# Third attention with its own context buffer; quantised layer with x*sigmoid(x) on ScalarE

## The edit

In the attention, the context probabilities get a buffer `l2_cprob` of their own, so that GpSimd's sums hold that buffer and no longer a self buffer. Group 1 of each unit is copied by ScalarE, which leaves VectorE one group of four. The layer-norm moments of the batch after next, their application and the transpose move to other units. In the quantised layer the gate function is one ScalarE step (`Silu`) where it was `Tanh` and a VectorE product, and ScalarE multiplies rows by their factor and adds the rounding constant, once for input rows and once for hidden rows.

```diff
+        l2_cprob = attn_region.take([P, NQ, BANK])
...
                 context_sums(b, 0)
+                if b + 2 < B:
+                    ln_gpsimd(pool, b + 2 + 4 * B)
                 if b + 1 < B:
                     prepare(b + 1)
-                if b + 2 < B:
-                    ln_gpsimd(pool, b + 2 + 4 * B)
                 context_sums(b, 1)
...  (TensorE)
+            turn(1)
             for u in range(B * BU):
...
-                    if g == 1 and v == 0 and b + 1 < B:
-                        turn(b + 1)
...
+                if v == BU - 1 and b + 2 < B:
+                    turn(b + 2)
...  (ScalarE)
+                evac(NQ * u + 1)
                 if u + 1 < B * BU:
                     exps(u + 1, 0)
                 if b + 1 < B:
-                    if v == 0:
-                        turn_evac(act, turns, xT)
                     if v == BU - 1:
                         values_out(b + 1)
                 evac(NQ * u + 2)
                 if u + 1 < B * BU:
                     exps(u + 1, 1)
+                if v == BU - 1 and b + 2 < B:
+                    turn_evac(act, turns, xT)
...  (VectorE)
-                    if u >= 2 and (u - 2) % TU == SELF:
-                        dve.wait_ge(s_csum, 2 * ((u - 2) // TU + 1))
+                    if u >= TU and k == SELF:
+                        dve.wait_ge(s_csum, 2 * (u // TU))
...
-                    if v == BU - 2:
+                    if v == TU:
                         ln_moments(dve, st, b + 2)
-                    if v == BU - 1:
+                    if v == TU + 2:
                         dve.wait_ge(s_ln_rstd, 4 * B + b + 3)
                         ln_apply(dve, b + 2, b + 2 + 25)
...
-                evac(NQ * u + 1)
...  (quantised layer, TensorE)
-                        pe.wait_ge(s_gated, NT + b * TB + j + 1)
+                        pe.wait_ge(s_act, NT + b * TB + j)
...  (ScalarE)
+            act.activation(w_sum[:, 0:1], w_sum[:, 0:1], ACT.Silu)
...
+                for j in range(TB):
+                    act.activation(f2_xs[:, j, :], f2_xs[:, j, :], ACT.Copy, scale=row_q[:, j:j + 1], bias=ROUND).then_inc(s_x_scaled, 1)
...
-                act.activation(f2_act[:, j, :], gate_ps[:, 0:I2], ACT.Tanh, scale=row_half[:, j:j + 1]).then_inc(s_act, 1)
+                act.activation(f2_act[:, j, :], gate_ps[:, 0:I2], ACT.Silu, scale=row_unit[:, j:j + 1]).then_inc(s_act, 1)
...
+                act.wait_ge(s_h_factor, b * TB + j + 1)
+                act.activation(f2_hs[:, j, :], f2_hs[:, j, :], ACT.Copy, scale=hrow_q[:, j:j + 1], bias=ROUND).then_inc(s_h_scaled, 1)
                 act.wait_ge(s_h_scaled, b * TB + j + 1)
                 act.activation(f2_hq[:, j, :], f2_hs[:, j, :], ACT.Copy, bias=-ROUND).then_inc(s_hq, 1)
...
+            act.activation(w_sum[:, 1:2], w_sum[:, 1:2], ACT.Exp)
...  (VectorE)
-                for j in range(TB):
-                    ins = dve.tensor_scalar(f2_xs[:, j, :], f2_xs[:, j, :], row_q[:, j:j + 1], ROUND, ALU.mult, ALU.add)
...
-                dve.scalar_tensor_tensor(out=h, in0=h, scalar=1.0, in1=gate_ps[:, 0:I2], op0=ALU.add, op1=ALU.mult)\
-                   .then_inc(s_gated, 1)
...
-                dve.tensor_scalar(h, h, q1, ROUND, ALU.mult, ALU.add).then_inc(s_h_scaled, 1)
```

More of the change, by code:

```diff
@@ L1777, in context_sums @@
                         pool.wait_ge(s_csum, 2 * (TB * b + j) + r)
-                    part = l2_prob[:, u % 2, :, r * HQ * SK:(r + 1) * HQ * SK].rearrange("p g (h k) -> p g h k", k=SK)
+                    part = l2_cprob[:, :, r * HQ * SK:(r + 1) * HQ * SK].rearrange("p g (h k) -> p g h k", k=SK)
                     width = SK // 2
@@ L1866, in scores, with out_waited @@
                 ins.then_inc(s_score, 1)
+            def out_waited(n):
+                if n % NQ == NQ - 1:
+                    pe.wait_ge(s_pt_b, n // NQ + 1)
+                else:
+                    pe.wait_ge(s_pt, TURN0 + (NQ - 1) * (n // NQ) + n % NQ + 1)
             def turn_probs(u, g):
@@ L1871, in turn_probs @@
                 if n >= 2:
[L1872 to L1875, removed]
+                    out_waited(n - 2)
+                probs = l2_prob[:, u % 2, :, :] if u % TU < SELF else l2_cprob
                 for t in range(BANK // P):
-                    ins = pe.transpose(l2_pt_ps[n % 2][:, t * P:(t + 1) * P], l2_prob[:, u % 2, t, g * P:(g + 1) * P], ident[:, :])
+                    ins = pe.transpose(l2_pt_ps[n % 2][:, t * P:(t + 1) * P], probs[:, t, g * P:(g + 1) * P], ident[:, :])
                 ins.then_inc((s_ptT, s_ptT_b)[n % 2], 1)
@@ L1884, in weigh @@
                 b, j, k = u // BU, u % BU // TU, u % TU
[L1885 to L1888, removed]
+                out_waited(n)
                 if k == 0 and t == 0:
@@ L1989, in exps @@
                 else:
-                    ps = l2_prob[:, u % 2, :, r * HQ * SK:(r + 1) * HQ * SK]
+                    ps = l2_cprob[:, :, r * HQ * SK:(r + 1) * HQ * SK]
                     ins = act.activation(ps, ps, ACT.Exp)
@@ L1994, in evac @@
             def evac(n):
-                act.wait_ge(s_ptT, TURN0 + n // 2 + 1)
+                if n % 2 == 0:
+                    act.wait_ge(s_ptT, TURN0 + n // 2 + 1)
+                else:
+                    act.wait_ge(s_ptT_b, n // 2 + 1)
                 if n >= NQ:
                     act.wait_ge(s_pv, PV0 + n - NQ + 1)
-                act.activation(flat(l2_probT[:, n % NQ, :, :]), l2_pt_ps[0], ACT.Copy).then_inc(s_pt, 1)
+                act.activation(flat(l2_probT[:, n % NQ, :, :]), l2_pt_ps[n % 2], ACT.Copy).then_inc(s_pt, 1)
             def products_out(b, j):
@@ L2070, in shift @@
                     st.done(dve.tensor_reduce(top_of, ps, AX, ALU.max))
-                    dve.tensor_tensor(heads(l2_prob[:, u % 2, :, :]), ps, top_of.unsqueeze(3).to_broadcast([P, NQ, HQ, SK]),
+                    dve.tensor_tensor(heads(l2_cprob), ps, top_of.unsqueeze(3).to_broadcast([P, NQ, HQ, SK]),
                                       ALU.subtract).then_inc(s_shift, 1)
@@ L2192, in flamingo @@
         row_q = scratch.take([P, TB])
-        row_half = scratch.take([P, TB])
-        row_sq = scratch.take([P, TB])
+        row_unit = scratch.take([P, TB])
         hrow_ss = scratch.take([P, TB])
@@ L2241, in flamingo @@
         s_hn = sem("hidden_times_norm")
+        s_x_factor = sem("row_rounding_factor_ready")
+        s_h_factor = sem("hidden_factor_ready")
         s_h_scaled = sem("hidden_scaled_and_rounded")
@@ L2469, in whole_rows @@
             def whole_rows(b):
-                act.wait_ge(s_x_scaled, b + 1)
+                act.wait_ge(s_x_factor, b + 1)
                 act.wait_ge(s_turned, turns.now())
+                for j in range(TB):
+                    act.activation(f2_xs[:, j, :], f2_xs[:, j, :], ACT.Copy, scale=row_q[:, j:j + 1], bias=ROUND).then_inc(s_x_scaled, 1)
+                act.wait_ge(s_x_scaled, TB * b + TB)
                 act.activation(flat(f2_xq), flat(f2_xs), ACT.Copy, bias=-ROUND).then_inc(s_xq, 1)
@@ L2527, in l2_ffn_vector @@
         def l2_ffn_vector(dve, st):
-            st.mark(dve.tensor_scalar(unit_x, w_mean[:, 0:1], 0.5 / 127.0, None, ALU.mult))
+            st.mark(dve.tensor_scalar(unit_x, w_mean[:, 0:1], 1.0 / 127.0, None, ALU.mult))
             st.done(dve.tensor_scalar(unit_h, w_mean[:, 1:2], 1.0 / 127.0, gates[:, 5:6], ALU.mult, ALU.mult))
@@ L2558, in rows_scaled @@
                 st.done(dve.reciprocal(row_q, row_top))
-                st.done(dve.scalar_tensor_tensor(out=row_q, in0=row_q, scalar=127.0, in1=row_s, op0=ALU.mult, op1=ALU.mult))
-                for j in range(TB):
-                    ins = dve.tensor_scalar(f2_xs[:, j, :], f2_xs[:, j, :], row_q[:, j:j + 1], ROUND, ALU.mult, ALU.add)
-                ins.then_inc(s_x_scaled, 1)
+                dve.scalar_tensor_tensor(out=row_q, in0=row_q, scalar=127.0, in1=row_s, op0=ALU.mult, op1=ALU.mult).then_inc(s_x_factor, 1)
             def row_factors(b):
@@ L2566, in row_factors @@
                     dve.wait_ge(s_act, b * TB + NT)
-                st.done(dve.tensor_scalar(row_half, row_top, unit_x, None, ALU.mult))
-                st.done(dve.scalar_tensor_tensor(out=row_sq, in0=row_half, scalar=2.0, in1=row_half, op0=ALU.mult, op1=ALU.mult))
+                    dve.wait_ge(s_h2, b * TB + 1)
+                st.done(dve.tensor_scalar(row_unit, row_top, unit_x, None, ALU.mult))
                 dve.engine_nop().then_inc(s_factors, 1)
@@ L2573, in hidden @@
                 dve.wait_ge(s_act, b * TB + (NT + j + 1))
-                dve.scalar_tensor_tensor(out=h, in0=h, scalar=1.0, in1=gate_ps[:, 0:I2], op0=ALU.add, op1=ALU.mult)\
-                   .then_inc(s_gated, 1)
-                dve.wait_ge(s_gated, NT + b * TB + j + 2)
                 dve.wait_ge(s_up, b * TB + (NT + j + 1))
-                dve.scalar_tensor_tensor(out=h, in0=h, scalar=row_sq[:, j:j + 1], in1=up_ps[:, 0:I2],
```

(4 more changed lines are left out.)

## What the kernel has to compute

```python
# attention: 32 heads of 8, a mask, and a second softmax over the context of 64 tokens
w = softmax(q @ k.T * inv_sqrt_d + attention_mask)          # per head, 256 x 256
attn_output = w @ v
a_scores = tanh(gate) * softmax(q @ a_k.T * inv_sqrt_d)     # per head, 256 x 64
attn_output = attn_output + a_scores @ a_v
# quantised layer
def bit_linear(x, w, g):
    xn = rms_norm(x, g)
    xq = activation_quant(xn)     # round(xn * 127 / max|xn|), per row
    wq = weight_quant(w)          # -1, 0 or 1 times a scale
    return xq @ wq.T
y = bit_linear(x, gate_w, gate_norm_w)
gate, up = jnp.split(y, 2, axis=-1)            # 704 each
h = gate * jax.nn.sigmoid(gate) * up
return bit_linear(h, down_w, down_norm_w)
```

## Baseline

| what | value |
|---|---|
| time, median of 3 (range) | 1077.6 us (1076.48 to 1078.52) |
| the profiled execution's own time | 1067.29 us |
| its span | 1065.5 us, granted TensorE clock 0.865 |
| busy: PE, VectorE, ScalarE, GpSimd | 787.9, 663.7, 379.8, 311.7 us |
| attention, exponentials (L1988, ScalarE) | 256 of 497 ns |
| attention, PSUM copies by ScalarE (L1998) | 80 of 581 ns |
| attention, PSUM copies by VectorE (L2078) | 80 of 688 ns |
| chain of waits, share by engine | PE 44%, VectorE 26%, issue 12%, GpSimd 6%, ScalarE 6% |

### Its profile

How to read it: one execution, slowest core, us unless ns; L and a number is a source line. 1 busy time by engine, 2 the same in 40 slices (tenths; PEclk the granted TensorE clock), 3 DMA queues, 4 the chain that set the end, 5 groups by cost and what they waited for, 6 DMA issues and landing times.

```text
span 1065.5 us, 15352 instructions
## 1 busy us (share of the span) xinstructions
PE 787.9 (74%) x5375; PEld 547.5 (51%) x5378; DVE 663.7 (62%) x1758; ACT 379.8 (36%) x923; POOL 311.7 (29%) x375
## 2 busy tenths in 40 slices
PE   7898899988998397867897998988963443255570
PEld 4674455566887286744454554554531222154460
DVE  3554776656886553256687887988859875812221
ACT  2342234331222022114675676668823331011110
POOL 1401000012331054255134323341132221067762
PEclk9999999998999589879898999999966565568876
DMA  8400000000000559842000000000048002034446
GB/s 332 131 1 1 0 1 1 1 1 1 1 1 30 183 180 291 251 155 69 2 6 7 2 12 1 2 2 2 2 175 354 0 1 79 5 78 80 80 70 148
DMA packets 30856, 72.85 MB, mean 68 GB/s; under 512 B 6807, under 2 KB 17752, under 8 KB 29405
## 3 DMA queue, kind: packets, MB, share of 16 engines
q1 hardware_dynamic: 22332, 56.67, 15.0%
q0 software_dynamic: 8448, 15.21, 7.6%
HBM read 57.69 MB, written 14.17 MB: 67 GB/s over the span
## 4 chain that ended last, share of the span: by engine, by line
PE 44%; DVE 26%; issue 12%; POOL 6%; ACT 6%; DMA 5%; SPq 1%; DVEq 0%; POOLq 0%; ACTq 0%
DVE attn_region L2060 4%; PE psum L712 4%; PE psum L1384 4%; PE psum L1834 3%; PE psum L1877 2%; PE psum L743 2%; PE psum L1121 2%; PE psum L1860 2%; POOL scratch L1782 2%; DMA ffn_region<-in_f_experts_dram 2%; PE psum L1061 2%; PE psum L1393 2%; ACT attn_region L1988 1%; PE psum L362 1%; DMA l_sums<-ffn_region,scratch 1%
## 5 line engine op out<-in xcount | busy, mean ns | idle before, releaser
L1988 ACT ACTIVATE attn_region<-attn_region 128x256 f32<-128x256 f32 x256 | 126.8, 497 | 35.2 <-DVE attn_region L2065 35.0
L1877 PE MATMUL psum<-ident,attn_region 128*128 128x128 f32 x640 | 106.7, 291 | 19.3 <-DVE scratch L2078 12.0
L2060 DVE CUSTOM_DVE_ANT_0 attn_region<-psum,attn_region 128x256 f32<-128x256 f32 x256 | 93.0, 419 | 35.7 <-PE psum L1860 30.1
L1877 PEld LDWEIGHTS psum<-ident,attn_region 128*128 128x128 f32 x640 | 69.3, 144 | 72.6 <-issue 58.4
L1434 DVE SCALAR_TENSOR_TENSOR scratch<-scratch,psum 128x256 f32<-128x256 f32 x36 | 15.2, 421 | 130.9 <-ACT scratch L1421 130.9
L201 POOL TENSOR_TENSOR ln_rstd<-ln_mv,minus_half 128x2 f32<-128x2 f32 x20 | 14.3, 713 | 227.3 <-DVE ln_mv L185 227.2
L712 PE MATMUL psum<-ffn_region,xT 128*128 128x512 f32 x128 | 61.7, 620 | 0.0
L2078 DVE COPY scratch<-psum 128x512 f32<-128x512 f32 x80 | 55.0, 688 | 6.9 <-PE psum L1877 6.4
L1782 POOL TENSOR_TENSOR scratch<-attn_region 128x512 f32<-128x512 f32 x16 | 20.3, 1271 | 131.0 <-ACT attn_region L1991 129.8
L2787 POOL DMA_INDIRECT l_sums<-ffn_region,scratch x32 | 50.6, 1580 | 26.4 <-DVE ffn_region L2912 19.5
L1898 PE MATMUL psum<-scratch,attn_region 128*32 128x128 f32 x1024 | 55.1, 287 | 0.9 <-ACT scratch L2004 0.9
(11 more groups left out here) (389 smaller groups left out, 1853.0 us busy)
## 6 DMA issues: line engine op xcount, KB each, us to landing
ffn_region<-in_f_experts_dram SPq DMA_DIRECT2D x33, 384.0 KB, 5.5
attn_region<-in_f_experts_dram SPq DMA_DIRECT2D x4, 3072.0 KB, 20.4
l_expert_rows<-prob SPq DMA_DIRECT2D x16, 256.0 KB, 4.4
ffn_region<-in_f_w_dram SPq DMA_DIRECT2D x1, 2048.0 KB, 11.4
attn_region<-in_l_wo_dram SPq DMA_DIRECT2D x1, 2048.0 KB, 20.0
attn_region<-in_l_w_dram SPq DMA_DIRECT2D x1, 1536.0 KB, 6.9
ffn_region<-in_f_gate_dram SPq DMA_DIRECT2D x1, 1408.0 KB, 6.6
attn_region<-in_l_w_dram SPq DMA_DIRECT2D x4, 256.0 KB, 5.0
```

Source lines behind the costliest of these rows:

```text
L1877: ins = pe.transpose(l2_pt_ps[n % 2][:, t * P:(t + 1) * P], l2_prob[:, u % 2, t, g * P:(g + 1) * P], ident[:, :])
L1988: ins = act.activation(ps, ps, ACT.Exp, bias=l2_neg[:, u % 2, r, g:g + 1], accum_out=l2_sum[:, j, h:h + 1])
L2060: st.mark(dve.tensor_tensor_reduce(out=l2_prob[:, u % 2, g, r * S:(r + 1) * S], in0=l2_sc[g][:, r * S:(r + 1) * S], in1=l2_mask[:, b % 2, ...
```

## A guess before measuring

The prediction took TensorE as nearly the bound in the attention and VectorE as the bound in the quantised layer. 7 + 12 = 19 us off 1077.6 gave 1058.5 us, range 1047 to 1068.

## Measured

Run time went down by 2.8%.

The kernel after takes 1048.54 us (median of 4, 1042.37 to 1052.08) beside 1078.06 us before (median of 4, 1076.48 to 1079.88): ratio 0.972, 95% interval 0.9671 to 0.9768, some 29.5 us less. The profiled executions differ by 26.1 us of span, 1065.5 against 1039.4. Medians are over all executions of a kernel, ratios and intervals leave out those that ran in a slower state, so the two can differ by some tenths of a per cent.

What follows compares the result with a forecast made beforehand.

Steps and rivals of the forecast that it cites:

- both of its terms: Third attention: 7 us in all from the batch boundaries; quantised layer: 12 us in all from work taken off VectorE.
- the two stages: The third attention, about 495 to 786 us of the profiled span, and the quantised layer, about 787 to 905 us.
- the sum of 19 us: Whole kernel: 7 us from the attention plus 12 us from the quantised layer, taken off 1077.6 us.
- 7 us for the attention: Third attention: about 2 to 3 us per batch boundary from own buffer, earlier moments and earlier transpose.
- 12 us for the quantised layer: Quantised layer: 4.4 us a batch off VectorE, less 1 us, so 3.4 us a batch; first batch gains little.
- TensorE's work stays, so little of it is time: Third attention: moving 40 copies relieves VectorE of 27 us, loads ScalarE with 23 us, but saves little time.
- The boundary term: Attention's batch boundaries: VectorE's 1.65 us idle for GpSimd's sums is removed; about 2 to 3 us each, 7 in all.
- VectorE was called the bound of every batch: Quantised layer: VectorE taken as the bound, 22.16 of 26 us per batch, with ScalarE only 8.46.
- the 1.2 us a batch: Quantised layer: two hidden scalings of 0.59 us each leave VectorE per batch, part of the 4.4 us.
- The way to slower: Sigmoid step sharing no function table: 40 reloads, 32 us, about 1090 us; slower by over 0.2% given 0.07.

## Review

### Why the forecast's direction held and both of its terms were off

**The main cause.** 19.7 of the profiled execution's 26.1 us come from the third attention, where TensorE's idle time between the first and the last scores fell from 35.6 to 20.8 us. Its waits that end on VectorE fell from 25.3 to 7.7 us, and its waits for ScalarE stayed about where they were (9.6 and 9.0 us). Two parts of the change make it, each cut short without the other: with the PSUM copy's move to ScalarE alone the attention was 7.8 us shorter, with own buffer, moments and transpose alone 6.1 us, with both 19.7 us.

**The forecast's size.** It had 1058.5 us with a range of 1047 to 1068; measured are 1048.54. The direction, the two stages and the range hold, the sum of 19 us (which gives 1058.6) is 10 short of the 29.5 between the medians. The two stages account for 26.5 us; the other 3 lie within the scatter of the unchanged first layers, whose end moved between 489 and 505 us from run to run, and against later medians of the kernel before, 1075.04 and 1075.14, the distance is 26.5 us too. That the range held owes something to luck: 7 us for the attention was 12.7 too little and 12 us for the quantised layer 5.3 too much. With the attention's 19.7 and its own 12 the forecast would have been 1045.9 us, below the range.

**The failed step: "TensorE's work stays, so little of it is time".** The forecast saw TensorE busy 46 of 50 us, called that nearly the bound, and gave nothing for relieving VectorE of 27 us of copies. A bound of 92% leaves time to win wherever its idle time ends on the engine that is relieved, and the trace of before said so: of TensorE's 35 us of waiting, 25.3 ended on VectorE, and 10.1 on those very copies. This list of waits would have put the term at some 10 us; the move alone gave 7.8, because over half of the waits that it took from VectorE came back as waits for ScalarE (18.3 us where it was 9.6). In the kernel after, TensorE is busy 49.12 of 50 us.

**The boundary term was nearly right in itself and wrong as a sum.** The forecast counted 7 us, 2 to 3 us a boundary, for the units between batches whose scores come late because VectorE waits for GpSimd's sums. Own buffer, moments and transpose alone measured 6.1 us. Late units stood at two boundaries of before, 13.7 and 11.9 us behind the unit ahead of them, and took 8.6 us each with this part alone. What the forecast missed is that terms of this kind do not add: with the copy's move alone VectorE came earlier to the boundary and waited 2.46 us for GpSimd's sums instead of 1.65, and TensorE waited 7.1 us for transposed rows instead of 1.8. Taking both away gave 5.9 us more than the two gains apart. Of these, 3.3 are TensorE's idle time, which fell from 35.6 us to 28.1 with the copy's move alone, to 31.6 with the rest alone and to 20.8 with both; the rest is mostly its busy time, whose cause stays open.

**Own buffer or earlier schedule: one would do.** With the move and the schedule, but the probabilities in the shared buffers, the attention took 275.1 us, with the move and the buffer, but the old schedule, 276.9; with all three 274.9. The forecast gave the gain to both and could not tell them apart. The runs say that either removes VectorE's wait for the sums at the boundaries, 1.65 and 1.71 us before. The late units go with the schedule: they take 8.7 and 7.2 us with the schedule and shared buffers, 11.7 and 10.1 with the own buffer and the old schedule, which other units partly win back.

**The quantised layer: VectorE was called the bound of every batch, and it is only that of one.** The forecast took 3.4 us in each of about three and a half batches, 12 us; the layer became 6.7 us shorter. The load came off VectorE nearly as counted: it was busy 16.4 us less over the four batches, 4.1 a batch where the forecast had 4.4 (the 1.51 us of row scaling that it took from one batch is 1.1 on average). It was the price of that load that failed. The time from the first batch's last addition to the second's did shrink by 3.9 us, where VectorE had been full (22.2 of 26 us). In the last two batches, which prepare fewer new rows, VectorE was busy only 19.6 of 24.6 and 15.5 of 22.3 us before and already waited 1.34 and 3.11 us for the down product; it waits 3.17 and 4.02 us after, and they gain 2.0 and 1.0 us. The chain there runs from the hidden rows' factor through ScalarE, TensorE and back. On it ScalarE's scaling pass takes 0.88 us and VectorE's took 0.59: with that pass alone put back on VectorE the layer took 107.9 us, within the 107.3 to 109.1 of the kernels that have it on ScalarE. So the 1.2 us a batch that the forecast counted for it show no gain. How the 6.7 us divide between the gate in one step and the input rows' scaling was not tested. The first batch gained nothing; the forecast had said little, because its rows are scaled before they are needed. The trace has it otherwise: ScalarE, busy with another copy until 772.1 us, scales the rows only then, TensorE waits 2.57 us for them where it waited 1.63, and VectorE's first wait for the products grew from 4.06 to 6.20 us.

**The way to slower did not happen.** The forecast feared reloads of ScalarE's function table around the sigmoid step. The trace after shows two loads of 1.28 us in these stages, which had none before: one ahead of 9.49 us of idle time and one after ScalarE's last hidden rows, and none between the gate step and the copies and squares. The Trainium skill, page "ScalarE activation tables: per-element evaluation and per-set limits", section "What a function is on this engine", puts two functions of different sets one load of 1283 ns apart and lets functions of one set follow each other without any. The trace agrees, with 1.28 us.

### What to carry to other kernels

Before giving nothing for work taken from an engine that is not the bound, read what the bound engine's idle time ends on: 25 of TensorE's 35 us ended on VectorE, and that was the room. Work in an engine's queue costs its duration and also the wait that it ties the queue to: the same 0.69 us copy on VectorE, one a unit, done ahead of the next unit's masking (the shift) and not behind it, made the attention 45 us longer. Two waits on one loop can hide each other, so test them together as well as apart, and do not count a load as gone when it only changes engines along the same chain.

### What the runs showed of the hardware

That a reorder of one copy per unit, with nothing added, makes VectorE wait 80.8 us in the copies and the kernel 4.3% slower was more than expected. ScalarE took 69.6 us for 120 copies of 588 ns where it took 46.5 us for 80 of 581, and TensorE's waits for them grew only from 6.9 to 8.1 us.

TensorE's granted clock, as a share of its upper level and a mean from the first to the last scores of the attention, was 0.96 before, 0.97 after and 0.94 with the copy first on VectorE. The busy time of the same 2368 products goes with it over all runs: 233.3 us at 0.98 (own buffer and old schedule), 234.4 to 235.3 at 0.97, 238.6 to 240.2 at 0.96, 239.8 at 0.95 (the copy's move alone) and 247.2 at 0.94. It does not simply follow the idle time: at 0.95 TensorE stood idle 28.1 us, before, at 0.96, 35.6 us. In windows of 10 us the clock of before is 0.89 and then 0.77 at the first boundary, where TensorE was busy 5.89 and 9.73 us, and it falls to 0.83 twice more after that; in the kernel after it is 1.00, the upper level, in every window from 582 us to the last scores.
